# A transformer layer on one core: the output projection as three fp16 products, and a new written-out order

## The chip, the cores and the metric

The kernel runs on one core of one Trainium2 chip. What counts is the time of an execution in device microseconds. The kernel before takes 1601.32 us, the median of three runs (1599.76 to 1602.91). The trace below is of one profiled execution, taken by the hardware profiler. PE is TensorE (PEld its weight loads), DVE VectorE, ACT ScalarE, POOL GpSimd, SP SyncE, which here only issues DMAs.

## The reference

Thirty-two images of 256 x 256 become 256 tokens of width 256 each by differences of neighbouring pixels; 77 text tokens are put behind them, so an image has S = 333 rows. Then comes one transformer layer without scale or shift in its norms:

```python
h = concatenate([clip(sum(abs(conv(x))), 0, 1), txt], axis=1)      # 32 x 333 x 256
h = h + attention(layernorm(h))       # 16 heads of 16, bias -slope * |i - j|
h = h + ffn(layernorm(h))
# attention ends with: out @ W_out.T + b_out
# ffn: relu(bitlinear(x, w_fc) + gate * (x @ v.T @ fast_b.T @ u.T)) ** 2, then bitlinear with w_proj
```

The change concerns `out @ W_out.T`, the projection, and the addition of its result to h.

## The kernel before, in words

**Pipeline.** One pass of the loop (`body`, on every engine) is 16 steps. It holds the attention of one image ("own"), the projection and ffn of the image before ("prev"), the last third of the ffn's output of the one before that ("late"), q, k and v of the next image ("next") and the loading of the one after it ("load"). Passes -1 to 1 are written out ahead of the loop and four behind it; passes -1 and 0 also prepare the weights (ternary weights, scales, transposes), by the names with a star in `PREPARE`.

**Order.** `ORDER` lists for each step what happens in which order. The numbers 0, 1 and 2 are TensorE's three score units. A unit is the scores of two heads for one third of the rows; it either goes to DVE for the row maxima ("max", 2 units in an even step, 1 in an odd one) or to ACT for the exponentials ("exp"). The three units use the slots 0, 1 and 2 of PSUM in turn, so a unit can't start before the unit that last used its slot is emptied; "empty0" to "empty2" are the places at which DVE or ACT do that. The other names are pieces of work; each engine takes from the list those that it has a part in, in this order. So an engine never overtakes within its list, and what stands ahead of a piece holds it up.

**Banks.** Every piece that TensorE computes besides scores is written to one of two PSUM banks, by `BANK_OF`. TensorE waits (`fill_wait`) until the last piece in this bank is drained by ACT or DVE; these wait (`take_wait`) until it is filled.

**The pieces around the change.** pv0 to pv3 multiply probabilities with v for four heads each; ACT copies the result (`take_pv`), otok0 to otok3 transpose it and DVE divides by the sums (`head_outputs`). ont0 and ont1 transpose the heads' outputs back; ACT writes the rounded part o_normT_high (L628) and DVE the rest, o_normT_low (L862). proj0 (two thirds of the rows) and proj1 (the last) multiply them with W_out's two parts: for each of two chunks of 128 there are the products high x high, high x low and low x high, so 18 matmuls of 256 columns an image (`proj`, `split_product`, L1112). Both operands are float32r, which the trace prints as f32. DVE adds the old h at L957 and L961 into h_mid. "*norm2" is its layer norm on DVE, POOL takes the root (`make_rstd`), ACT normalizes ("*normalize2"), x2t0 and x2t1 transpose, and z, ffn0 to ffn7, the squares ("*square0" to "*square6") and y0 to y2 are the ffn. mt0 to mt3 transpose the row maxima of a group of four heads, which SP then loads into q_aug. xt0, xt1, qk0 to qk3, v01 and v2 are for the next image; q, k and v already use weights that are scaled by W_UNIT = 64 and split into two fp16 parts, and the factor is taken away where bank is read.

**SP and POOL** have orders of their own, in their `body`. SP issues per image 48 loads of q and k (`load_aug`, 12 for each of four groups), 8 of maxima (`load_max`) and 10 others, each behind its wait; a wait holds up all that follow it.

## Time and profile before

| | us |
|---|---|
| median of three runs | 1601.32 |
| the profiled execution | 1599.14 |
| its span, first to last instruction | 1597.4 |
| PE busy | 1475.7 (92%) |
| DVE busy | 1327.6 (83%) |
| ACT busy | 1132.3 (71%) |
| POOL busy | 658.1 (41%) |

Busy shares are averages over the whole span; a matmul's end is modelled and lies after the next one's start. The start of one instruction to the start of the next is the measured distance. In brackets at the end of a row stands how long the engine had been idle and what released it. "x3" means three instructions in one row.

### The profile page before, as it was taken

What the parts mean: (1) busy time and instruction counts of PE and PEld (TensorE: products, weight loads), DVE (VectorE), ACT (ScalarE), POOL (GpSimd) and SP (SyncE); (2) the same over time, 40 slices, a digit from 0 to 9 for tenths busy, and PEclk for the clock granted to TensorE, in tenths of its full rate; (3) what the DMA queues carried; (4) which work ended last, traced back from release to release, by engine and by line L of the source; (5) the groups of instructions that cost most, each with busy time, mean ns of one, the idle gap of its engine ahead of it and who ended that gap; (6) DMA issues with size and microseconds to landing.
All of it is one profiled execution on the core that took longest, in us unless ns stands there. A gap on an engine that the chain in (4) does not pass through costs nothing.

```text
span 1597.4 us, 52653 instructions
## 1 busy us (share of the span) xinstructions
PE 1475.7 (92%) x15616; PEld 959.0 (60%) x15616; DVE 1327.6 (83%) x4876; ACT 1132.3 (71%) x2700; POOL 658.1 (41%) x521
## 2 busy tenths in 40 slices
PE   4779999999999999999999999999999999999984
PEld 2446566666666666666666666666666666666653
DVE  6988888888888888888888888888888888888842
ACT  2467777777777777777777777777777777777762
POOL 3233443354454334445433444533444443344312
PEclk9799999999999999999999999999999999999998
DMA  4221222221122222122222212222221222221110
GB/s 133 66 64 36 76 75 75 74 66 52 61 74 75 75 70 69 48 64 75 74 75 65 75 49 64 75 74 75 65 74 48 64 75 74 74 66 61 37 40 17
DMA packets 120108, 105.79 MB, mean 66 GB/s; under 512 B 29988, under 2 KB 111188, under 8 KB 120072
## 3 DMA queue, kind: packets, MB, share of 16 engines
q1 hardware_dynamic: 120072, 105.33, 21.4%
q8 instruction: 20, 0.33, 0.1%
q14 instruction: 16, 0.13, 0.0%
HBM read 23.14 MB, written 10.91 MB: 21 GB/s over the span
## 4 chain that ended last, share of the span: by engine, by line
PE 53%; DVE 18%; issue 11%; ACT 9%; SPq 6%; DMA 1%; DVEq 1%; POOL 1%; ACTq 0%; POOLq 0%
PE bank L1195 12%; PE slot L1061 11%; PE bank L1238 10%; DVE slot L869 9%; PE bank L1112 6%; SPq L450 5%; PE bank L1085 4%; PE bank L1104 3%; PE bank L1122 2%; ACT xn L707 2%; PE bank L1240 2%; DVE stats L876 2%; DVE row_max L869 2%; ACT x2T_high L628 2%; PE slot L1066 1%
## 5 line engine op out<-in xcount | busy, mean ns | idle before, releaser
L869 DVE CUSTOM_DVE_ANT_0 slot<-slot,dist 128x333 f32<-128x333 f32 (+1 forms) x1536 | 735.5, 530 | 18.8 <-PE slot L1061 9.0
L662 ACT ACTIVATE probsT<-slot 128x333 f32<-128x333 f32 (+1 forms) x1536 | 581.4, 443 | 176.0 <-PE slot L1066 170.5
L1061 PE MATMUL slot<-q_aug,k_aug 62*128 62x333 f16 (+1 forms) x1536 | 245.4, 314 | 35.9 <-DMA q_aug<-max_rows 18.6
L541 POOL TENSOR_TENSOR act_T_low<-relu_T,act_T_high 128x666 fp32r<-128x666 f32 x128 | 203.4, 1601 | 132.5 <-DVE act_T_high L1002 104.7
L1061 PE MATMUL slot<-k_aug,q_aug 48*128 48x333 f16 (+1 forms) x1536 | 243.1, 312 | 11.3 <-DMA k_aug<-qk_parts 9.2
L1085 PE MATMUL bank<-probsT,v_sb 128*32 128x333 f32 (+1 forms) x3072 | 243.8, 450 | 6.2 <-DMA v_sb<-v_next 3.9
L869 DVE DVE_READ_ACCUMULATOR2_ANT row_max<- 128x1 f32 (+1 forms) x1536 | 213.5, 139 | 0.7
L578 POOL TENSOR_TENSOR x<-x,h_mid 128x768 f32<-128x768 f32 x32 | 58.0, 1814 | 350.9 <-DVE x L937 350.9
L1195 PE MATMUL bank<-w2T,act_T_high 128*128 128x256 f32 (+1 forms) x768 | 193.7, 291 | 8.2 <-DVE xT_low L862 4.3
L1066 PEld LDWEIGHTS slot<-blocks 64*128 64x128 f16 (+1 forms) x3072 | 169.6, 102 | 34.7
L1195 PE MATMUL bank<-w2T,act_T_low 128*128 128x256 f32 (+1 forms) x768 | 185.5, 280 | 0.0
L1066 PE MATMUL slot<-blocks 64*128 64x64 f16 (+2 forms) x3072 | 173.3, 187 | 0.0
L1061 PEld LDWEIGHTS slot<-q_aug,k_aug 62*128 62x128 f16 (+1 forms) x1536 | 84.3, 100 | 145.6 <-issue 121.7
L1238 PE MATMUL bank<-x2T_high,w1T_ternary 128*128 128x333 f16 x512 | 153.8, 311 | 4.5 <-ACT relu_T L622 2.2
L571 POOL TENSOR_TENSOR qk_parts<-qk,qk_parts 128x666 f16<-128x666 f32 x64 | 93.3, 1458 | 150.0 <-DVE qk_parts L974 150.0
L1238 PE MATMUL bank<-x2T_low,w1T_ternary 128*128 128x333 f16 x512 | 152.2, 308 | 0.0
L1085 PEld LDWEIGHTS bank<-probsT,v_sb 128*32 128x32 f32 (+1 forms) x3072 | 92.2, 110 | 97.7 <-issue 36.1
L1195 PEld LDWEIGHTS bank<-w2T,act_T_high 128*128 128x128 f32 (+1 forms) x768 | 133.4, 174 | 22.8 <-DVE xT_low L862 11.3
L589 POOL TENSOR_TENSOR h_bias<-h_new,bias_bc 128x768 f32<-128x768 f32 x32 | 58.3, 1823 | 203.6 <-DMA h_old<-h_bias 203.6
L1195 PEld LDWEIGHTS bank<-w2T,act_T_low 128*128 128x128 f32 (+1 forms) x768 | 133.9, 174 | 0.0
L1061 PEld LDWEIGHTS slot<-k_aug,q_aug 48*128 48x128 f16 (+1 forms) x1536 | 82.0, 100 | 66.5 <-issue 40.4
L651 ACT ACTIVATE oT<-bank 128x333 f32<-128x333 f32 x128 | 57.7, 451 | 89.1 <-PE bank L1085 89.1
(146 smaller groups left out, 2896.5 us busy)
## 6 DMA issues: line engine op xcount, KB each, us to landing
v_sb<-v_next SPq DMA_DIRECT2D x32, 768.0 KB, 3.7
q_aug<-qk_parts SPq DMA_DIRECT2D x768, 20.8 KB, 1.9
k_aug<-qk_parts SPq DMA_DIRECT2D x768, 20.8 KB, 1.9
h_old<-h_bias SPq DMA_DIRECT2D x32, 384.0 KB, 2.6
imgA<-x_dram SPq DMA_DIRECT2D x32, 256.0 KB, 2.7
out_dram<-x SPq DMA_DIRECT2D x32, 256.0 KB
imgB<-x_dram SPq DMA_DIRECT2D x32, 128.0 KB, 2.4
q_aug<-max_rows SPq DMA_DIRECT2D x256, 2.6 KB
```

Source lines behind the costliest of these rows:

```text
L450: sp.dma_start(aug[row:row + HD, 2 * g:2 * g + 2, :], qk_parts[lo + 32 * a:lo + 32 * a + 32, part, n, :]).then_inc(aug_loaded[g], 16)
L541: pool.tensor_tensor(act_T[1][:, m:m + 2, :], relu_T[:, m:m + 2, :], act_T[0][:, m:m + 2, :].bitcast(F32), ALU.subtract).then_inc(squares_ ...
L571: pool.tensor_tensor(qk_parts[:, 1, two, :], qk[:, two, :], qk_parts[:, 0, two, :], ALU.subtract).then_inc(low_ready, 1)
L589: pool.tensor_tensor(h_bias[:, :, :], h_new[:, :, :], bias_bc[:, 1:2, :].to_broadcast([P, NT, D]), ALU.add).then_inc(h_bias_ready, 1)
L662: last = act.activation(probsT[0:rows(t), h % RING, t, :], slot[k][0:rows(t), i, 0:S], ACT.Exp, scale=slope(h) / UNIT)
L869: last = dve.tensor_tensor_reduce(slot[k][0:rows(t), i, 0:S], slot[k][0:rows(t), i, 0:S], dist[0:rows(t), (2 - t) * P:(2 - t) * P + S], 1. ...
L1061: last = pe.matmul(slot[k][0:rows(t), a, 0:S], lhs, rhs, start=True, stop=(what == "max"))
L1066: last = pe.matmul(slot[k][0:rows(t), a, first:end], blocks[at, n, 0:rows(t)], blocks[at, 2, 0:end - first], start=False, stop=(n == 1))
L1085: last = pe.matmul(ps[32 * j:32 * j + 32, 0:S], v_sb[0:rows(u), u, h, :], probsT[0:rows(u), h % RING, u, :], start=(u == 0), stop=(u == NT ...
L1112: last = pe.matmul(dst, lhs(a, c), rhs(b, c), start=(c == 0 and (a, b) == products[0]), stop=(c == n - 1 and (a, b) == products[-1]))
L1195: last = pe.matmul(ps[0:rows(n), 0:D], act_T[part][:, m, n * P:n * P + rows(n)], w2T[:, m, :], start=(m == 0 and part == 0), stop=(m == NM ...
L1238: pe.matmul(ps[:, 0:S], w1T[:, c, n * P:(n + 1) * P], x2T[part][:, c, 0:S], start=(c == 0 and part == 0), stop=False)
```

## The change

W_out's two parts and the two parts of the heads' outputs become fp16. W_out is multiplied by 64 before it is split, as W_qkv is, and DVE multiplies by 1/64 where it adds h: one `scalar_tensor_tensor` in place of one `tensor_tensor`, for proj0 and proj1. The number of matmuls and their shapes stay. `ORDER` and `BANK_OF` are written anew in all steps; SP loads v before the maxima of mt1 and the text before those of mt3; POOL does the sum of edges and the low part of the second half of q and k before h_bias.

```diff
 ORDER = {
-    0: [0, 1, "empty1", "empty0", 2, "pv3", "empty2", "xt0", "xt1"],
-    1: [0, "*scales1", 1, 2, "*tern0", "empty0", "empty1", "empty2", "otok3", "y2"],
-    2: [0, 1, "empty0", 2, "empty1", "mt1", "qk0", "empty2", "ont1", "*scales2"],
-    3: [0, 1, "*tern1", "empty1", "*split", 2, "empty0", "qk1", "*high0", "empty2", "proj0", "*proj0", "*lowu"],
-    4: [0, 1, "empty0", "empty1", 2, "empty2", "qk2", "proj1", "pv0"],
-    5: [0, "*proj1", 1, "*norm2", "*wo", "empty0", 2, "empty2", "qk3", "empty1", "mt2"],
-    6: [0, "w2t0", "empty0", 1, "*tern2", 2, "empty2", "empty1", "otok0", "v01", "*normalize2"],
-    7: [0, 1, "empty1", "empty0", "x2t0", "x2t1", 2, "*tern3", "empty2", "scale2", "*split"],
-    8: [0, 1, "empty0", "empty1", "ut0", 2, "z", "*edges", "pv1", "mt3", "empty2"],
-    9: [0, 1, "empty0", "w1t0", 2, "*high1", "empty1", "w1t1", "ffn0", "ffn1", "empty2", "v2"],
-    10: [0, 1, "ut1", "*square0", 2, "empty1", "empty0", "empty2", "ffn2", "ffn3"],
-    11: [0, 1, "empty0", "*square2", "w2t1", "empty1", "low_bv", "ffn4", "*split", "ffn5", 2, "w1t2", "empty2",
-        "*round2", "*square4", "otok1"],
-    12: [0, "ffn6", "w2t2", "empty0", 1, 2, "empty2", "ffn7", "empty1", "mt0"],
-    13: [0, 1, "*square6", "empty0", "empty1", 2, "*round6", "empty2", "*norm1", "pv2"],
-    14: [0, 1, "empty0", 2, "empty2", "y0", "empty1", "w2t3", "w1t3", "otok2"],
-    15: [0, 1, "empty1", "empty0", 2, "empty2", "*split", "y1", "ont0", "*normalize1"],
+    0: [0, "empty0", 1, 2, "empty1", "empty2", "xt0", "pv3"],
+    1: [0, 1, "*scales2", 2, "empty1", "empty0", "xt1", "y2", "empty2", "otok3", "*wo"],
+    2: [0, 1, "*scales1", "empty0", 2, "mt1", "empty2", "empty1", "qk0", "ont1"],
+    3: [0, "empty0", "*proj0", 1, "qk1", 2, "empty1", "empty2", "*high0", "*split"],
+    4: [0, "empty0", "proj0", "proj1", 1, "*lowu", 2, "empty1", "empty2"],
+    5: [0, "mt2", "empty0", "pv0", "*tern0", "*norm2", 1, 2, "empty2", "qk2", "empty1", "otok0"],
+    6: [0, 1, "ut0", "empty0", "*normalize2", 2, "*tern1", "empty2", "empty1", "qk3", "*tern2", "v01"],
+    7: [0, 1, "empty0", "empty1", "x2t0", "x2t1", "*high1", 2, "*split", "*proj1", "empty2"],
+    8: [0, 1, 2, "empty0", "empty1", "scale2", "empty2", "*edges", "z", "pv1"],
+    9: [0, 1, "w1t0", "empty0", "w2t0", 2, "empty2", "empty1", "ffn0", "ffn1"],
+    10: [0, 1, "low_bv", "mt3", "empty1", "empty0", "v2", "*square0", "otok1", 2, "empty2", "ffn2", "ffn3", "w2t1"],
+    11: [0, 1, "empty1", "*tern3", "empty0", 2, "*square2", "empty2", "*split", "*round2", "ffn4", "ffn5"],
+    12: [0, "w2t2", 1, 2, "empty1", "*square4", "empty0", "empty2", "ffn6", "ut1", "ffn7", "*square6"],
+    13: [0, "empty0", 1, 2, "w1t1", "empty1", "empty2", "mt0", "*round6", "pv2"],
+    14: [0, 1, 2, "w1t2", "*norm1", "empty0", "empty2", "empty1", "ont0", "y0"],
+    15: [0, 1, "*normalize1", 2, "empty1", "*split", "empty0", "otok2", "empty2", "y1", "w1t3", "w2t3"],
 }
@@ BANK_OF
-    "xt0 otok3 mt1 ont1 proj0 proj1 mt2 v01 x2t1 ffn1 mt3 ffn3 ffn5 ffn6 ont0 pv2 mt0 otok2 low_bv w1t0 w1t1 w2t0 w2t1 w2t2 z ut1".split(),
-    "pv3 y2 xt1 qk0 qk1 qk2 pv0 otok0 qk3 x2t0 ffn0 pv1 ffn2 otok1 v2 ffn4 ffn7 y0 y1 w1t2 scale2 w1t3 w2t3 ut0".split(),
+    "xt0 xt1 otok3 qk0 qk1 proj1 pv0 otok0 v01 x2t1 ffn1 ffn2 v2 ffn4 ffn6 ont0 mt0 otok2 scale2 w2t1 z".split(),
+    "pv3 y2 mt1 ont1 proj0 qk2 mt2 qk3 x2t0 ffn0 pv1 mt3 otok1 ffn3 ffn5 ffn7 pv2 y0 y1 low_bv w1t0 w1t1 w1t2 w1t3 w2t0 w2t2 w2t3 ut0 ut1".split(),
@@
-        wo = pair("wo", [P, NC, D])
+        wo = pair("wo", [P, NC, D], F16)
-        o_normT = pair("o_normT", [P, NC, SP3])
+        o_normT = pair("o_normT", [P, NC, SP3], F16)
@@ SP body
                 if has("own", it):
-                    load_max("mt1", 1, it)
                     step_taken(sp, "v2", it, back=1)
...
                     sp.dma_start(v_sb[:, :, :, :], v_next[:, :, :, :]).then_inc(v_loaded, 16)
+                    load_max("mt1", 1, it)
...
-                if has("own", it):
-                    load_max("mt3", 3, it)
                 if has("load", it):
                     wait_alone(sp, xn_ready, it + 2)
                     wait_alone(sp, h_bias_ready, it + 2)
                     load_text(it + 2)
+                if has("own", it):
+                    load_max("mt3", 3, it)
@@ POOL body
                     make_rstd(1, it - 1)
+                if has("load", it):
+                    sum_edges(it + 2)
                 if has("next", it):
+                    low_part(nxt, 1)
                     if has("own", it):
                         wait_alone(pool, h_old_loaded, it * 16 + 16)
                     pool.tensor_tensor(h_bias[:, :, :], h_new[:, :, :],
...
-                if has("load", it):
-                    sum_edges(it + 2)
-                if has("next", it):
-                    low_part(nxt, 1)
@@ DVE
-                    step(split(wo, wo_raw, everything))
+                    step(dve.tensor_scalar(wo[0][everything], wo_raw, W_UNIT, None, ALU.mult))
+                    step(dve.scalar_tensor_tensor(out=wo[1][everything], in0=wo_raw, scalar=W_UNIT, in1=wo[0][everything],
+                                                  op0=ALU.mult, op1=ALU.subtract))
@@ proj0 (proj1 alike)
-                    take(name, it, lambda ps: dve.tensor_tensor(
-                        h_mid[:, 0:2, :].rearrange("p t d -> p (t d)"), ps[:, :],
-                        h_old[:, 0:2, :].rearrange("p t d -> p (t d)"), ALU.add))
+                    take(name, it, lambda ps: dve.scalar_tensor_tensor(
+                        out=h_mid[:, 0:2, :].rearrange("p t d -> p (t d)"), in0=ps[:, :], scalar=1.0 / W_UNIT,
+                        in1=h_old[:, 0:2, :].rearrange("p t d -> p (t d)"), op0=ALU.mult, op1=ALU.add))
```

## Rows read from the trace of the kernel before

**Rows 1.** The page's busy time of each engine, with its share of the span.

```profile
PE 1475.7 (92%) x15616; PEld 959.0 (60%) x15616; DVE 1327.6 (83%) x4876; ACT 1132.3 (71%) x2700; POOL 658.1 (41%) x521
```

**Rows 2.** Windows, one steady stretch: busy us by engine (instructions), clock, DMA share, GB/s.

```profile
746.60:793.20 46.60, 44.92 (x487) 29.36 (x486) 40.21 (x151) 34.91 (x84) 20.27 (x17) 1.00 0.22 68
```

**Rows 3.** The line that drains proj0: duration ns min/median/max, first and last start.

```profile
L957 DVE TENSOR_TENSOR h_mid<-bank,h_old x32: 682/684/693, 114.0 to 1560.7; 128x512 f32<-128x512 f32 x32
```

**Rows 4.** Timeline of PE, one pass: start us, length us, instruction, idle time before.

```profile
763.86 0.55 PE L1104 MATMUL bank<-ident,xn 128*128 128x128 f32 x3
...
765.06 0.32 PE L1061 MATMUL slot<-q_aug,k_aug 62*128 62x333 f16 x2
...
779.82 0.32 PE L1061 MATMUL slot<-k_aug,q_aug 48*128 48x333 f16 x2
...
780.88 0.55 PE L1122 MATMUL bank<-ident,oT 128*128 128x128 f32 x3
...
784.41 0.30 PE L1061 MATMUL slot<-k_aug,q_aug 48*128 48x333 f16 x2
785.30 0.32 PE L1061 MATMUL slot<-q_aug,k_aug 62*128 62x333 f16 x2 [0.59 <-DMA q_aug<-max_rows]
...
786.02 0.30 PE L1227 MATMUL bank<-x2T_high,z_weights 128*32 128x333 f16 x1
...
797.54 0.32 PE L1061 MATMUL slot<-q_aug,k_aug 62*128 62x333 f16 x2
...
808.21 0.32 PE L1061 MATMUL slot<-k_aug,q_aug 48*128 48x333 f16 x2
...
808.80 1.89 PE L1085 MATMUL bank<-probsT,v_sb 128*32 128x333 f32 x24
```

**Rows 5.** Timeline of PE: proj0's first, second and last, v01's first and last matmul.

```profile
772.22 0.36 PE L1112 MATMUL bank<-wo_high,o_normT_high 128*128 128x256 f32 x1
772.41 0.28 PE L1112 MATMUL bank<-wo_low,o_normT_high 128*128 128x256 f32 x1
...
773.59 0.28 PE L1112 MATMUL bank<-wo_high,o_normT_low 128*128 128x256 f32 x1
...
781.27 0.27 PE L1112 MATMUL bank<-wqkv_high,xT_high 128*128 128x256 f16 x1
...
782.47 0.27 PE L1112 MATMUL bank<-wqkv_high,xT_low 128*128 128x256 f16 x1
```

**Rows 6.** Groups by line, weight loads: busy us, mean ns of one, idle time before.

```profile
L1112 PEld LDWEIGHTS bank<-wo_high,o_normT_high 128*128 128x128 f32 x192 | 36.2, 188 | 8.8 <-DVE o_normT_low L862 2.5 <-DVE h_mid L957 1.6
...
L1112 PEld LDWEIGHTS bank<-wqkv_high,xT_high 128*128 128x128 f16 x192 | 19.1, 100 | 9.8 <-ACT relu_T L622 7.8
```

**Rows 7.** Groups by line on DVE: the row maxima, one head each, and v's drain.

```profile
L869 DVE CUSTOM_DVE_ANT_0 slot<-slot,dist 128x333 f32<-128x333 f32 (+1 forms) x1536 | 735.5, 530 | 18.8 <-PE slot L1061 9.0 <-DVE w_nat L800 0.6
...
L904 DVE SCALAR_TENSOR_TENSOR v_next<-bank,bias_bc 128x512 f32<-128x512 f32 x64 | 35.7, 558 | 9.0 <-PE bank L1112 6.9 <-issue 0.3 <-DVE w_nat L800 0.2
```

**Rows 8.** Timeline of ACT in the same pass.

```profile
781.52 1.57 ACT L707 ACTIVATE x<-h_mid,shift,rstd 128x256 f32<-128x256 f32 x3
...
784.71 0.77 ACT L662 ACTIVATE probsT<-slot 77x333 f32<-77x333 f32 x2
...
786.88 1.05 ACT L655 ACTIVATE edges<-edges 128x1024 f32<-128x1024 f32 x1
...
796.75 0.75 ACT L701 ACTIVATE act_T_high<-relu_T 128x666 fp32r<-128x666 f32 x1
```

**Rows 9.** Timeline of SP in the same pass: loads issued.

```profile
774.76 2.51 SPq L450 DMA_DIRECT2D q_aug<-qk_parts  x4
...
782.59 1.33 SPq L457 DMA_DIRECT2D q_aug<-max_rows  x2
```

**Rows 10.** Timeline of POOL: h_bias, then sum of edges and low part, then image tokens.

```profile
787.02 1.82 POOL L589 TENSOR_TENSOR h_bias<-h_new,bias_bc 128x768 f32<-128x768 f32 x1 [6.40 <-DMA h_old<-h_bias]
...
791.72 1.91 POOL L564 TENSOR_SCALAR h_new<-edges 128x512 f32<-128x512 f32 x1
```

More of the change, by code:

```diff
@@ L745, in step @@
                 dve.wait_ge(dve_step, steps[0])
-            def split(parts, src, where):
-                step(dve.tensor_copy(parts[0][where], src))
-                return dve.tensor_tensor(parts[1][where], src, parts[0][where].bitcast(F32), ALU.subtract)
             everything = (slice(None), slice(None), slice(None))
@@ L860, in take_low @@
                 k = BANK_OF[name]
-                high_part = parts[0][:, c, :].bitcast(F32) if parts is o_normT else parts[0][:, c, :]
-                dve.tensor_tensor(parts[1][:, c, :], bank[k][:, 0:SP3], high_part, ALU.subtract).then_inc(drained[k], 1)
+                dve.tensor_tensor(parts[1][:, c, :], bank[k][:, 0:SP3], parts[0][:, c, :], ALU.subtract).then_inc(
+                    drained[k], 1)
             def maxima(n, p, t, k, second):
@@ L956, in take_general @@
                         wait_alone(dve, y_summed, it - 1)
-                    take(name, it, lambda ps: dve.tensor_tensor(
-                        h_mid[:, 0:2, :].rearrange("p t d -> p (t d)"), ps[:, :],
-                        h_old[:, 0:2, :].rearrange("p t d -> p (t d)"), ALU.add))
+                    take(name, it, lambda ps: dve.scalar_tensor_tensor(
+                        out=h_mid[:, 0:2, :].rearrange("p t d -> p (t d)"), in0=ps[:, :], scalar=1.0 / W_UNIT,
+                        in1=h_old[:, 0:2, :].rearrange("p t d -> p (t d)"), op0=ALU.mult, op1=ALU.add))
                 if name == "proj1":
-                    take(name, it, lambda ps: dve.tensor_tensor(h_mid[:, 2, :], ps[:, 0:D], h_old[:, 2, :], ALU.add))
+                    take(name, it, lambda ps: dve.scalar_tensor_tensor(
+                        out=h_mid[:, 2, :], in0=ps[:, 0:D], scalar=1.0 / W_UNIT, in1=h_old[:, 2, :], op0=ALU.mult,
+                        op1=ALU.add))
                 if kind == "ffn" and n % 2:
```

## The prediction

> **What bounds the kernel now.** I read the busy table of the page first. TensorE's matmuls are busy 92% of the span, VectorE 83%, ScalarE 71% [rows 1]. Then one window of the steady middle: in 46.6 us PE is busy 44.92, DVE 40.21, ACT 34.91, POOL 20.27, at a granted clock of 1.00 [rows 2]. The drain of proj0 comes once an image: 32 times from 114.0 to 1560.7, so 46.7 us per image [rows 3]. TensorE sets that period, but it isn't full of work: a matmul's modelled end lies after the start of the next, so short waits hide in "busy". Only the distance from one start to the next shows them.
>
> Read so, the three score units of a step need 0.59 us when nothing holds them (step 0, 808.21 to 808.80) and took 1.61 in step 8 (784.41 to 786.02, with 0.59 shown as waiting for the row maxima's DMA) [rows 4]. Over 16 steps the units took 13.1 us (48 units; step 1 begins at 765.06, step 0 at 808.21) where 16 unhindered steps need some 10; about 0.4 more lies in the two transposes of xn, which took 1.20 together (763.86 to 765.06) [rows 4]. With smaller delays at the general products I put TensorE's own work at 42.6 us an image and its waiting at 4.1. So two things can be won: a shorter product, at most its own length, and the 4.1 us, which depend on the order alone.
>
> **The change, part by part.**
>
> The product. proj0 has twelve matmuls of 256 columns; their starts run from 772.22 to 773.59, 1.37 us; v01, the same shape in fp16, from 781.27 to 782.47, 1.20 us [rows 5]. Inside, the pace is (773.59 - 772.41)/10 = 0.118 against 0.109; the rest is the first gap, 0.19 [rows 5]. So proj0 saves 0.17. proj1, half as long, saves 5 x 0.009 = 0.05 and up to 0.04 of its first gap. I take 0.25 an image, 8 us in 32. Bounds: the pace alone, 16 x 0.009 = 0.14 (4.6 us); with both first gaps whole, 0.32 (10 us). The mean durations of one matmul would have shown nothing: they are latencies, not paces.
>
> The weight loads differ more, 188 ns for wo's operand against 100 for wqkv's [rows 6], but starts lie 0.118 apart while a load takes 0.188, so loads overlap and don't set the pace by their length; this is a rival below.
>
> The drains. h_mid becomes a multiply and add in one instruction. The trace has none of this shape, but v_next's has the same operands: mean 558 ns over equal numbers with 512 and 256 columns [rows 7]; h_mid of 512 columns now takes 684 [rows 3], so nothing, within 0.02 us either way. The splits of o_norm write fp16 as xT's do: nothing. The weight's own preparation is once: nothing, but it moves into an early step of the first pass, where DVE has most of the other preparations too; those are dealt out over other steps without a change in their sum. I take 0 and keep 4 us either side for the first two passes. The tail loses about 1 us: otok3 now follows y2 on TensorE, where the last image's chain waits for it; that is in these 4.
>
> The order: waits that go. (1) xt1 moves from step 0 to step 1, and into bank 0. It no longer waits for ScalarE to empty pv3's bank: 0.36 [rows 4]. Next late would be bank 0 itself, emptied on DVE behind two maxima units; a unit is two heads of 735.5/1536 = 0.48, so 0.96 [rows 7]; TensorE meanwhile has pv3 and three score units, so it comes in time. (2) Step 8. ScalarE starts the three normalisations at 781.52, behind exponentials and copies that its order puts ahead; then come x2T's copies and the exponentials that empty a slot, from 784.71 to 785.48, and only after them unit 2 can start [rows 8]. In the new order the normalisations stand ahead of the exponentials of step 6 and of qk3, while TensorE does qk3 and v01 before it needs x2. I reckon 0.65 left of the 1.0 here and 0.3 in step 7. (3) Step 6, whose units take 1.06 (779.82 to 780.88) because one waits behind norm2 on DVE [rows 4]: pv0 and qk2 now cover norm2, 0.15 of 0.46 left.
>
> The order: waits that come. (4) mt2 in step 5 takes bank 1, which proj0 fills just before; DVE empties it only behind the maxima of step 4 (0.96) and its own 0.68: 0.4, and 0.15 for pv0 behind proj1. (5) "*edges" stands ahead of z on ScalarE, 1.05 us [rows 8]; ffn0 waits for z: 0.3, where step 9 now waits about as long for DVE. (6) mt0 in step 13 takes bank 0 from ffn6, whose relu stands behind the two activations of "*square4", 0.75 each [rows 8]: 0.35. (7) 0.3 in small ones at v2, ffn6 and the slots.
>
> Sum: 0.65 + 0.15 + 0.55 + 0.3 + 0.35 + 0.3 = 2.3 us of waits an image. That is far under 4.1, but I don't take the difference: reckoning the old order by the same queue sums (each engine's items in order, each bank and slot freed by its last reader) gives 2.45, not 4.1, because every handover costs more than I put down. So I compare like with like: 2.3 against 2.45, 0.15 us an image. Scaled by 4.1/2.45 it would be 0.25. The ends: 0.9 won, if handovers cost the new order only half of what they cost the old one (half of 4.1 - 2.3); 0.5 lost, if the waits that come stand (1.2 without (5), which replaces one of its size) and only xt1's 0.36 and step 6's 0.31 go. I take 0.15, from the reckoning whose error lies on both sides.
>
> SyncE's queue. Its twelve loads of group 0 start at 774.76 and mt2's pair follows at 782.59 [rows 9]; the maxima let TensorE go at 785.30, 10.5 us after the start [rows 4, 9]. mt2 is made earlier on TensorE, but its load stays behind these twelve, so an earlier mt2 alone wins nothing. From the score of step 3, which frees them, to step 8 I reckon 10.4 us, so this wait is hidden in (2) and about equally late.
>
> Whole: (0.25 + 0.15) x 30 full images = 12 us. The profiled execution took 1599.14 us (span 1597.4), 2.2 under the median of 1601.32; 1599.14 - 12 = 1587 for such a one, 1589 for the median.
>
> **Rivals.**
>
> Order wins as drawn (faster by more): the waits of (1), (2) and (3) go at their traced size and the ones that come are covered; about 1 us an image on top of the product, 30 x 1.25 = 38 us, 1564. For it: steps 0, 6, 7 and 8 hold 2.1 of the 4.1 us. Against it: DVE has 40.2 of 46.6 busy, so a wait removed from TensorE tends to come back at DVE's next slot. 21%.
>
> The order takes the product's gain back: 0.4 us less of waits won than forecast, which lies within the ends above; time within 3 us of before. 10%.
>
> A new late transfer (slower): mt3's load. Now it is issued ahead of the text load, and the exponentials of group 3 need it in step 12, at 797.54 [rows 4]. In the new order SyncE first waits for h_bias, and POOL makes h_bias behind the sum of edges and the low part of q and k: 4.70 for the three (787.02 to 791.72) [rows 10], behind "*edges", 1.05 [rows 8]. With an estimated 0.4 for issuing the text and 2.7 from issue to release (782.59 to 785.30), the chain is 8.9 us from the start of "*edges"; at 786.88 that is 795.8, so 1.7 spare by the old clock, some 0.6 by my reckoning of the new. Beyond that every us is paid once an image. At 1.6 late it costs 1.0, less 0.4: +18 us, 1619. 14%. For it: four engines in series. Against it: the spare time.
>
> The bank waits (4) and (6) larger than reckoned by 0.7 together, 0.3 net: 1610. 10%.
>
> The product doesn't speed up (fp16 at 0.118): only 0.15 x 30 = 4.5, 1597. 3%; v01 speaks against it.
>
> The weight loads of wo cost their full difference: 18 x 0.088 = 1.6 us an image, 50 us in all, 1550. For it: the two durations [rows 6]. Against it: proj0's starts, which leave 0.009 a matmul to win. 2%. The Trainium skill (TensorE: Matmul & The Clock Gate, section Weight-path perf modes) says that a full 128-column weight which is not fp32 is loaded by a faster path, and that the measured factor is about 2; the trace agrees with that for the load, 188 to 100, and not for the pace of the products.
>
> **How the numbers follow.** Forecast 1589, own range 1577 to 1597: 40%. Order wins 21%, weight loads 2%, no faster product 3%: faster by over 0.2% (3.2 us, what a measurement of this kernel can tell) together 66%. Same 10%. Slower 14 + 10 = 24%. The range takes in the centres of both sides with some of their spread: 1558 to 1620, which leaves out about one in ten at either end.
>
> **What would show it.** Starts of proj0's matmuls 0.109 apart, 1.20 from first to last: the product. The distance between drains of proj0 in the middle at 46.3: the sum. A score unit of step 12 held by the row maxima's DMA: the late transfer. mt2 waiting for h_mid and mt0 for a relu: (4) and (6). The prediction is wrong if the middle's period rises, or falls below 45.6.

## The result, and the profile after

The kernel after takes 1573.57 us, the median of four runs (1572.33 to 1574.31); the kernel before took 1602.12 beside it (four runs, 1599.76 to 1604.27). The ratio is 0.983, with a 95% interval of 0.9812 to 0.9848: 28.5 us faster. The forecast was 12 us, 1589, with 1577 to 1597 as its own range; the time lies outside that and inside the wide range. The profiled execution took 1573.33, its span 1571.5.

The busy table of the page after, to be read beside [rows 1]:

```profile
PE 1446.3 (92%) x15616; PEld 949.4 (60%) x15616; DVE 1319.3 (84%) x4876; ACT 1125.7 (72%) x2700; POOL 650.9 (41%) x521
```

No share moved by more than one per cent: 26 us of span went, and the table doesn't say from where. The drains of proj0 do, once an image [rows 3]: in the steady middle 26 distances took 1215.4 us before and take 1188.0 after, so the period fell from 46.75 to 45.69 and 27.4 us went there. The first passes, the last images and the tail together became 1.5 longer (27.4 less the 25.9 of span).

Two marks on TensorE divide an image so that everything found below falls into place: mt1's first matmul in step 2 and ffn0's in step 9. The windows between them, first from ffn0 to the next mt1 (steps 9 to 15, 0 and 1), then from mt1 to ffn0 (steps 2 to 8), before:

```profile
742.51:769.05 26.54, 26.19 (x274) 17.26 (x270) 22.34 (x84) 19.25 (x48) 11.75 (x9) 1.00 0.13 33
769.05:789.26 20.21, 18.88 (x219) 12.21 (x218) 18.01 (x68) 15.81 (x39) 8.67 (x8) 1.00 0.34 113
```

and after (length, then busy PE, PEld, DVE, ACT, POOL, clock, DMA share, GB/s):

```profile
729.24:755.17 25.93, 25.48 (x273) 17.52 (x273) 22.10 (x83) 19.33 (x48) 12.83 (x11) 1.00 0.11 29
755.17:774.93 19.76, 18.44 (x216) 11.54 (x215) 17.95 (x69) 15.52 (x38) 7.41 (x7) 1.00 0.37 122
```

The first stretch lost 0.61 us. There PE is busy 0.98 of the time, DVE 0.85: TensorE's own stretch, in which a wait that goes is won. The second lost 0.45. There PE, DVE and ACT are busy 0.93, 0.91 and 0.79, and hand over to each other all the time. DVE's busy time stayed (18.01 and 17.95); its idle time fell from 2.20 to 1.81.

**The first stretch** holds steps 0 and 1. PE's timeline before has these rows besides the one of xt0 in [rows 4]:

```profile
764.58 0.55 PE L1104 MATMUL bank<-ident,xn 128*128 128x128 f32 x3 [0.17 <-ACT oT L651]
...
765.71 0.55 PE L1122 MATMUL bank<-ident,oT 128*128 128x128 f32 x3
766.41 0.35 PE L1195 MATMUL bank<-w2T,act_T_high 128*77 128x256 f32 x1 [0.15 <-DVE xT_low L862]
...
769.05 0.22 PE L1096 MATMUL bank<-ident_half,max_parts 128*8 128x128 f16 x1
```

and after:

```profile
748.94 0.55 PE L1101 MATMUL bank<-ident,xn 128*128 128x128 f32 x3
749.42 1.90 PE L1082 MATMUL bank<-probsT,v_sb 128*32 128x333 f32 x24
...
751.90 0.55 PE L1101 MATMUL bank<-ident,xn 128*128 128x128 f32 x3
752.21 0.36 PE L1192 MATMUL bank<-w2T,act_T_high 128*77 128x256 f32 x1
...
754.15 0.49 PE L1119 MATMUL bank<-ident,oT 128*128 128x128 f32 x3
754.57 0.32 PE L1058 MATMUL slot<-k_aug,q_aug 48*128 48x333 f16 x2
755.17 0.31 PE L1093 MATMUL bank<-ident_half,max_parts 128*8 128x128 f16 x3
```

From start to next start, the two transposes of xn took 1.20 before (763.86 to 765.06) and take 0.48 + 0.31 = 0.79; otok3 with the handover behind it took 0.70 (765.71 to 766.41), because y2 stood for xT's low part, and takes 0.42. Together 0.69 us, which is the stretch's gain and a little more.

**The second stretch** holds the product. Its pace is as forecast; three of proj0's matmuls after, the first, second and twelfth:

```profile
758.66 0.27 PE L1109 MATMUL bank<-wo_high,o_normT_high 128*128 128x256 f16 x1
758.77 0.27 PE L1109 MATMUL bank<-wo_low,o_normT_high 128*128 128x256 f16 x1
...
759.86 0.27 PE L1109 MATMUL bank<-wo_high,o_normT_low 128*128 128x256 f16 x1
```

1.20 us from first to last, 0.109 each, against 1.37 [rows 5]. But who waits for it? The groups by line give DVE's drain of proj0, first before, then after; behind the bar are busy us, mean ns, and DVE's idle time ahead of all 32, with its cause:

```profile
L957 DVE TENSOR_TENSOR h_mid<-bank,h_old 128x512 f32<-128x512 f32 x32 | 21.9, 685 | 2.8 <-PE bank L1112 2.7
```

```profile
L952 DVE SCALAR_TENSOR_TENSOR h_mid<-bank,h_old 128x512 f32<-128x512 f32 x32 | 21.9, 685 | 2.8 <-PE bank L1109 2.8
```

2.8 us in 32 images. Before, all of it lies ahead of the drains of the first and the last three images (1.94 in the last alone), after, ahead of the last one. In every steady image it is 0.00: VectorE comes to the product late and finds it ready. It could be seen before the change that a shorter product shortens no wait there. Near the end of the stretch, step 8 after (PE):

```profile
770.20 0.32 PE L1058 MATMUL slot<-k_aug,q_aug 48*128 48x333 f16 x2
771.38 0.32 PE L1058 MATMUL slot<-q_aug,k_aug 62*128 62x333 f16 x2 [0.86 <-DMA q_aug<-max_rows]
...
771.58 0.32 PE L1058 MATMUL slot<-k_aug,q_aug 48*128 48x333 f16 x2
```

The wait for the maxima's DMA didn't go, as (2) had it; at 0.86 it is longer than before [rows 4]. But it isn't what ends the stretch. ffn0's first row, 3.55 us later:

```profile
774.93 0.30 PE L1235 MATMUL bank<-x2T_high,w1T_ternary 128*128 128x333 f16 x1 [0.15 <-DVE z_parts L927]
```

ffn0 follows z's low part on VectorE. From v01's drain at 768.74 to there VectorE has no gap above 0.15 us, and ScalarE had made its own part of z 0.40 before VectorE took it up.

### The profile page after: what moved, and what is told of

It reads as the page before. It is cut to its first block, busy times and chain, and to the rows that moved or that the text cites. A ratio compares the mean times of both kernels' runs of the same rounds, so it can differ in the third digit from the quotient of the medians.

```text
span 1571.5 us, 52654 instructions
## 1 busy us (share of the span) xinstructions
PE 1446.3 (92%) x15616; PEld 949.4 (60%) x15616; DVE 1319.3 (84%) x4876; ACT 1125.7 (72%) x2700; POOL 650.9 (41%) x521
## 4 chain that ended last, share of the span: by engine, by line
PE 48%; SPq 20%; DVE 15%; issue 9%; DMA 3%; ACT 3%; POOL 1%; DVEq 0%; POOLq 0%; ACTq 0%
SPq L449 13%; PE bank L1192 11%; PE slot L1058 8%; PE bank L1082 8%; DVE slot L864 7%; PE bank L1235 5%; PE bank L1109 5%; SPq L456 4%; PE bank L1101 3%; DMA q_aug<-max_rows 3%; PE bank L1119 2%; DVE row_max L864 2%; PE bank L1093 2%; DVE relu_T L963 2%; PE bank L1237 1%
## 5 line engine op out<-in xcount | busy, mean ns | idle before, releaser
L864 DVE CUSTOM_DVE_ANT_0 slot<-slot,dist 128x333 f32<-128x333 f32 (+1 forms) x1536 | 736.4, 529 | 41.2 <-PE slot L1058 25.9
L555 POOL TENSOR_TENSOR edges<-edges 128x512 f32<-128x512 f32 x32 | 40.7, 1272 | 242.5 <-ACT edges L653 242.5
```

What stands on the lines that cost most here:

```text
L864: last = dve.tensor_tensor_reduce(slot[k][0:rows(t), i, 0:S], slot[k][0:rows(t), i, 0:S], dist[0:rows(t), (2 - t) * P:(2 - t) * P + S], 1. ...
```

## The experiments

All times are medians; a ratio, with its 95% interval, is to the kernel before as it ran beside that kernel (medians of 1599.4 to 1602.1). The table gives the steady image, each number a mean over 16 images between 400 and 1200 us of the trace: ffn0 to mt1, mt1 to ffn0, and their sum, the period.

| kernel | ffn0 to mt1 | mt1 to ffn0 | period | time, us |
|---|---|---|---|---|
| before | 26.54 | 20.21 | 46.75 | 1602.12 |
| after | 25.92 | 19.77 | 45.69 | 1573.57 |
| e1_old_order_fp16 | 26.53 | 20.21 | 46.75 | 1597.00 |
| e2_new_order_f32r | 25.92 | 19.76 | 45.68 | 1572.51 |
| e3_xt1_back | 26.70 | 19.86 | 46.56 | 1591.01 |
| h5_steps_0_1 | 28.63 | 20.41 | 49.04 | 1667.19 |
| j1_steps_0_1_norm1 | 27.02 | 20.44 | 47.46 | 1623.12 |
| j3_norm1_early | 26.54 | 20.20 | 46.75 | 1598.72 |
| f1_v_first | 26.56 | 20.21 | 46.76 | 1602.20 |
| h1_norm_early | 26.54 | 20.24 | 46.78 | 1602.26 |
| h2_norm_late | 25.92 | 20.26 | 46.17 | 1587.21 |
| f5_one_issue_more | 25.94 | 20.20 | 46.14 | 1585.27 |
| f2_images_late | 25.92 | 19.76 | 45.68 | 1572.78 |
| e4_mt2_other_queue | 25.92 | 20.84 | 46.76 | 1603.36 |
| g1_images_by_pool | 25.92 | 20.84 | 46.76 | 1606.03 |
| h4_images_by_pool_split | 25.97 | 20.53 | 46.50 | 1592.63 |
| k2_high0_act | 25.91 | 19.64 | 45.55 | 1569.55 |
| k1_high0_act_images_late | 25.92 | 19.62 | 45.54 | 1563.18 |
| k3_high0_act_first | 25.92 | 19.62 | 45.55 | 1562.70 |
| k4_high0_act_first_f32r | 25.92 | 19.62 | 45.54 | 1561.70 |

### Product or order

e1 is the kernel before with the fp16 product and nothing else of the change (order, banks and queues old). e2 is the kernel after with float32r back (W_out unscaled, DVE's drain a plain addition again):

```diff
-        wo = pair("wo", [P, NC, D], F16)
-        o_normT = pair("o_normT", [P, NC, SP3], F16)
+        wo = pair("wo", [P, NC, D])
+        o_normT = pair("o_normT", [P, NC, SP3])
```

> The fp16 product alone, in the order and banks of the kernel before. Theory A (the product as forecast, 0.25 us an image): about 1594, period 46.5. Theory B (the product is worth more than its pace, because the blocks of proj0 and proj1 shortened from 2.59 to 2.10 us an image in the changed kernel): 0.35 to 0.5 us an image, 1587 to 1591, period 46.25 to 46.4. Theory C (a product that ends earlier only waits earlier in the old order): within 3 us of 1602.

> The new order, banks and queues with the float32r product, its weight not scaled. Theory A: 0.25 us an image slower than the changed kernel, about 1582, period 45.95. Theory B: 1584 to 1589, period 46.05 to 46.2; the order alone is then worth 0.55 to 0.7 us an image, four times the forecast 0.15. Theory C: the order is all of it, 1574, period 45.7.

e1: 0.9986 (0.9976 to 0.9996), period unchanged. e2: 0.9829 (0.9806 to 0.9853), the kernel after's time and period. So the product is worth nothing in the steady image, in either order, and the order with its queues is the whole gain. e1's 2.5 us weren't taken apart: its trace is of the slowest of its executions, 1603.44 us, and there the middle is as before. On TensorE proj0 and proj1 together take 0.3 less in e1, of which 0.16 reach the next piece (pv0 starts 12.28 behind xt0 before, 12.12 in e1). Where that goes is seen in e1. DVE drains proj0 at 774.00, 10.43 behind xt0 (763.57); before it was 10.44 (774.30 less 763.86). TensorE keeps its lead of 0.16 up to step 6, where a unit's slot comes free from VectorE. That unit's row before, and in e1:

```profile
780.43 0.32 PE L1061 MATMUL slot<-q_aug,k_aug 62*128 62x333 f16 x2 [0.29 <-DVE row_max L869]
```

```profile
780.13 0.32 PE L1065 MATMUL slot<-q_aug,k_aug 62*128 62x333 f16 x2 [0.45 <-DVE row_max L871]
```

The wait grew by 0.16, and the unit starts 16.57 behind xt0 before and 16.56 in e1.

### Steps 0 and 1

e3 is the kernel after with these two steps as before; h5 the kernel before with them as after; j1 is h5 with "*normalize1" earlier too, and j3 that alone.

```diff
 e3 (from after), banks of pv3, xt0, otok3 and y2 exchanged:
-    0: [0, "empty0", 1, 2, "empty1", "empty2", "xt0", "pv3"],
+    0: [0, "empty0", 1, 2, "empty1", "empty2", "pv3", "xt0", "xt1"],
-    1: [0, 1, "*scales2", 2, "empty1", "empty0", "xt1", "y2", "empty2", "otok3", "*wo"],
+    1: [0, 1, "*scales2", 2, "empty1", "empty0", "empty2", "otok3", "y2", "*wo"],
 j1 (from before, xt1 in bank 0), h5 without the last pair, j3 the last pair alone:
+    0: [0, "empty0", 1, 2, "empty1", "empty2", "xt0", "pv3"],
+    1: [0, "*scales1", 1, 2, "*tern0", "empty1", "empty0", "xt1", "y2", "empty2", "otok3"],
-    15: [0, 1, "empty1", "empty0", 2, "empty2", "*split", "y1", "ont0", "*normalize1"],
+    15: [0, 1, "*normalize1", "empty1", "empty0", 2, "empty2", "*split", "y1", "ont0"],
```

> The changed kernel with only steps 0 and 1 as before: pv3, xt0, xt1, then otok3 ahead of y2 (pv3 and y2 in bank 0, xt0 and otok3 in bank 1, so that the banks still alternate). Theory A (xt1 behind pv3's drain and y2 behind xt1's are traced at 0.36 and 0.28 and nothing else covers them): 0.5 to 0.65 us an image slower, 1589 to 1593, period 46.2 to 46.35. Rival (a wait removed at TensorE comes back at DVE's next slot, so it was worth little): within 5 us of 1574.

> The kernel before, with steps 0 and 1 alone laid out as in the kernel after: xt0 ahead of pv3, xt1 in step 1 and in bank 0, otok3 behind y2. Theory (the period is a loop through TensorE, ScalarE and VectorE from step 0 to step 8, and most of the gain is in these two steps, since undoing them cost 0.87 of 1.06): the period falls from 46.75 by 0.5 to 0.9, 15 to 26 us. Rival (the gain needs the other steps too, step 8 above all, which is as it was here): less than 0.3 an image, under 9 us.

> The kernel before, with steps 0 and 1 laid out as in the kernel after, and with the normalisations of the next image's tokens put ahead of step 15's exponentials (they wait there for nothing: GpSimd's shift is ready 3.9 us before they start), so that xt0 ahead of pv3 finds its rows. Theory (the gain of the new order is the waits of xt1 and otok3 in steps 0 and 1, 0.8 us an image, once nothing new stands in their place): period from 46.75 down by 0.6 to 0.9, 17 to 27 us, about 1577. Rival 1 (other steps' waits take it back, as VectorE and ScalarE did with the shorter product): under 0.3. Rival 2: SyncE's loads of group 0 keep the period, as they start 10.5 us before step 8's unit in both kernels: under 0.3, with the wait for the maxima's DMA in step 8 grown by as much.

> The kernel before, with the normalisations of the next image's tokens ahead of step 15's exponentials and nothing else: the control to the last. All theories: no change, period 46.7 to 46.8, since xt0 stands behind pv3 here.

e3 gives 17 of the 28 us back: 0.9957 (0.9942 to 0.9972), with 0.78 more in TensorE's own stretch and 0.09 in the other. Its rows show the old waits again, xt1 0.17 behind ScalarE, y2 0.15 behind xT's low part.

The other way round it failed, twice. h5 is slower than before: 1.0414 (1.0385 to 1.0443). xt0 without pv3 ahead of it waits for its rows:

```profile
745.80 0.54 PE L1104 MATMUL bank<-ident,xn 128*128 128x128 f32 x3 [1.69 <-ACT xn L707]
```

j1 takes that wait away and is still at 1.015 (1.0133 to 1.0167), because the next one in the queue appears, ont0's bank:

```profile
775.42 0.55 PE L1104 MATMUL bank<-ident,xn 128*128 128x128 f32 x3 [0.69 <-DVE o_normT_low L862]
```

j3 changes nothing (0.9998, 0.9983 to 1.0012), as expected. So my expectation for h5 and j1 was wrong: the layout of steps 0 and 1 is worth its 0.7 only together with what the new order does in steps 13 to 15 ("*normalize1" early, ont0 in step 14). That rests on e3 and on these two waits; a kernel with just those pieces moved wasn't run. In h5 and j1 GpSimd also holds up the rounding "*high1" on VectorE in step 9 (last section). The same hold stands in f1 and h1, where the period is within 0.03 of before, so it doesn't explain these losses.

### SyncE's queue

f1 is the kernel before with v ahead of mt1 in SyncE's order, as in the kernel after; f5 the kernel after with one DMA more there; f2 with the images' loads in a place where SyncE was idle.

```diff
 f1 (from before):
+                    sp.dma_start(v_sb[:, :, :, :], v_next[:, :, :, :]).then_inc(v_loaded, 16)
                     load_max("mt1", 1, it)
-                    sp.dma_start(v_sb[:, :, :, :], v_next[:, :, :, :]).then_inc(v_loaded, 16)
 f5 (from after):
-                sp.dma_start(imgA[:, :, 0:IMG], img.rearrange("(t p) c -> p t c", p=P)).then_inc(images_loaded, 16)
+                for t in range(2):
+                    sp.dma_start(imgA[:, t, 0:IMG], img[t * P:(t + 1) * P, :]).then_inc(images_loaded, 16)
 f2 (from after), in place of load_images(it + 2) at the start of the pass:
                     load_max("mt0", 0, it)
+                    wait_alone(sp, edges_ready, it + 3)
+                    load_images(it + 3)
```

> The kernel before, with one thing of the new one: SyncE loads v ahead of the maxima of mt1, all else as it was. Theory (SyncE's queue is part of the loop that sets the period): in the kernel before, SyncE stands 0.78 us for ScalarE's copy of mt1 with v behind it; with v first it has 0.5 to 0.8 us less from the loads of group 3 to those of mt2, so the period falls from 46.75 by 0.3 to 0.8, 8 to 24 us in all, about 1583. Rival (SyncE's wait is hidden and the gain is TensorE's written order alone): no change, period 46.75, within 3 us of the kernel before.

> The kernel after, with the first of the four image loads cut into two of half the size: the same bytes, one more instruction on SyncE ahead of mt2's load (0.55 us by the neighbours). Theory (SyncE's queue in the loop): the period rises from 45.69 by 0.35 to 0.6, some 10 to 17 us. Rival (TensorE's order alone sets the period): nothing, within 3 us of the kernel after.

> The kernel after, with the image's four loads taken a place earlier in SyncE's queue: behind mt0's, ahead of the loads of group 3, where SyncE stood 1.50 us for the scores of step 15; they take 2.3 us there. Theory (SyncE's queue in the loop): 2.3 us less stand between the loads of group 3 and mt2's, but these start 0.8 later, so the loop through SyncE is at least 1.5 shorter; the next limit (ScalarE's exponentials free step 8's unit 2 only 0.20 us after the maxima's DMA frees unit 1) leaves 0.2 to 0.9 of it: period 44.8 to 45.5, 5 to 24 us less than after. Rival (TensorE's order alone): no change against the kernel after.

f1: 1.0013 (0.9999 to 1.0027), nothing. In step 8 the unit that waits for the maxima's DMA starts 0.28 earlier (15.97 behind mt1 for 16.25), but the next one waits for ScalarE instead and starts at 16.58 as before. f5: 0.9901 (0.9873 to 0.993), period up 0.45. f2: 0.9814 (0.9781 to 0.9847), nothing against after. So I was wrong to call this queue the loop that sets the period; it is close to it. The extra DMA takes 0.51 us of SyncE's time and costs 0.45, so there was 0.06 to spare. The place is not mt2's load, which I had in mind, but mt1's: a unit of step 4 waits for it. That unit in the kernel after, 5.62 behind mt1, and in f5, 6.25 behind:

```profile
760.79 0.32 PE L1058 MATMUL slot<-q_aug,k_aug 62*128 62x333 f16 x2
```

```profile
767.38 0.32 PE L1059 MATMUL slot<-q_aug,k_aug 62*128 62x333 f16 x2 [0.62 <-DMA q_aug<-max_rows]
```

In f2 the loads of group 0 start 1.2 us earlier, and step 8 no longer waits for mt2's; ScalarE's exponentials stand next. Step 8 and ffn0 in f2:

```profile
771.15 0.32 PE L1061 MATMUL slot<-q_aug,k_aug 62*128 62x333 f16 x2
...
772.02 0.32 PE L1061 MATMUL slot<-k_aug,q_aug 48*128 48x333 f16 x2 [0.49 <-ACT probsT L663]
...
775.55 0.30 PE L1238 MATMUL bank<-x2T_high,w1T_ternary 128*128 128x333 f16 x1 [0.15 <-DVE z_parts L930]
```

The first of these units starts 0.87 earlier than in the kernel after, the second 0.20, and ffn0 not at all: 19.76 behind mt1 in both. All of VectorE's 68 instructions between the marks stand within 0.01 us of where they stood. Neither wait of step 8 was on the way to ffn0; VectorE's work was.

### The place of the normalisations

h2 is the kernel after with "*normalize2" at the end of step 6; h1 the kernel before with it early, and f1's order of v.

```diff
 h2 (from after):
-    6: [0, 1, "ut0", "empty0", "*normalize2", 2, "*tern1", "empty2", "empty1", "qk3", "*tern2", "v01"],
+    6: [0, 1, "ut0", "empty0", 2, "*tern1", "empty2", "empty1", "qk3", "*tern2", "v01", "*normalize2"],
 h1 (from before):
-    6: [0, "w2t0", "empty0", 1, "*tern2", 2, "empty2", "empty1", "otok0", "v01", "*normalize2"],
+    6: [0, "w2t0", "empty0", "*normalize2", 1, "*tern2", 2, "empty2", "empty1", "otok0", "v01"],
```

> The kernel after, with the normalisations put back to the end of step 6, behind qk3 and v01. Theory (as for the last): period up from 45.69 by 0.4 to 0.9, 12 to 25 us. Rival: no change.

> The kernel before, with the normalisations of h_mid moved ahead of the exponentials and of v01 in step 6, as the kernel after has them, and with v ahead of mt1 in SyncE's queue (which alone changed nothing). Theory (the loop goes through norm2, its root, the normalisations, x2T's copies and the exponentials that free step 8's unit 2): period down by 0.2 to 0.6, 6 to 18 us. Rival (that place isn't on the loop, or the exponentials that now come later hold step 7's units as long): no change, or slower by up to 0.3.

h2: 0.9922 (0.9898 to 0.9947); 0.49 us an image is lost, as much as the second stretch had won. x2's transposes wait 0.51 for ScalarE, and behind them VectorE, which doesn't wait there in the kernel after:

```profile
775.98 1.02 DVE L856 TENSOR_TENSOR x2T_low<-bank,x2T_high 128x384 f16<-128x384 f32 x2 [0.47 <-ACT x2T_high L626]
```

So the early place of the normalisations is worth what it spares VectorE. h1: 1.0019 (1.0005 to 1.0033), no gain: in step 8 one unit waits 0.26 for the maxima's DMA and the next 0.28 for ScalarE. In the kernel before VectorE waits only 0.02 at that place, so there was nothing of this to win. Nor did ScalarE get there sooner: it works from pv0's copy at 778.10 to step 8's exponentials at 785.48 with 0.22 us of idle time, and in h1 the normalisations start 0.79 earlier but x2's copies 0.04 later.

### Work given to GpSimd

e4 is the kernel after with mt2's two loads issued by GpSimd, g1 with the images' loads issued there behind make_rstd(1), h4 is g1 with "*split" ahead of "*high0" in step 3.

```diff
 e4:
+                    for a in range(2):
+                        pool.dma_start(q_aug[HALF * a + KLIN:HALF * a + KMAX, 4:6, :],
+                                       max_rows[4 * a:4 * a + 4, 0, :]).then_inc(max_loaded[2], 16)
 g1, in place of SyncE's:
+                    wait_alone(pool, edges_ready, it + 3)
+                    load_images(pool, it + 3)
```

> The changed kernel with the two loads of mt2's maxima issued by POOL behind the root of the second norm instead of by SP behind twelve loads of q and k. Theory A (the unit of step 8 waits 0.86 us for this load, and nothing else is as late): period 44.9, about 1550. Rival B (ScalarE's exponentials of step 7 empty the slot of the next unit at the same time, so the wait only changes its name): period 45.5 to 45.7, 1568 to 1574. Rival C (POOL's own issue holds up the normalisation or h_bias): slower than 1574.

> The kernel after, with the image's four loads issued by GpSimd behind the root of norm2, where it stood idle 7.6 us, instead of by SyncE. Theory (SyncE's queue in the loop): 2.3 us less for SyncE in each image; the next limit leaves 0.2 to 0.9 of it, period 44.8 to 45.5 (1550 to 1568). Rival 1 (TensorE's order alone): no change, 1573. Rival 2: GpSimd's issuing holds VectorE up, as an operation of GpSimd did in the run before (1.43 in place of 0.17 us): slower than after.

> The kernel after, with the images loaded by GpSimd as in the run that took 1606, and in step 3 the row maxima's split ahead of the rounding of q and k, so that VectorE's split doesn't start beside GpSimd's low part, which that rounding lets go. Theory (the 1.26 us by which VectorE's split is held beside GpSimd are the whole loss of that run): the split takes 0.17 again, period 45.6 to 45.7 (about 1573), since with SyncE eased the loop through ScalarE stands. Rival (issuing on GpSimd itself costs the time): period stays near 46.76.

e4: 1.0022 (1.001 to 1.0034); g1: 1.0035 (1.0022 to 1.0048). Both lose 1.07 an image, all of it between mt1 and ffn0, and neither answers the question it was made for, because of one instruction of VectorE. In e4, DVE's and POOL's timeline:

```profile
771.25 1.43 DVE L893 SCALAR_TENSOR_TENSOR max_parts<-row_max,max_parts 128x12 f16<-128x12 f32 x1
```

```profile
771.21 1.45 POOL L569 TENSOR_TENSOR qk_parts<-qk,qk_parts 128x666 f16<-128x666 f32 x1 [2.98 <-DVE qk_parts L975]
```

and in the kernel after:

```profile
759.79 0.17 DVE L889 SCALAR_TENSOR_TENSOR max_parts<-row_max,max_parts 128x12 f16<-128x12 f32 x1
```

```profile
759.83 1.45 POOL L570 TENSOR_TENSOR qk_parts<-qk,qk_parts 128x666 f16<-128x666 f32 x1 [3.06 <-DVE qk_parts L971]
```

0.17 us where VectorE starts 0.04 ahead of GpSimd, 1.43 where it starts 0.04 behind. Up to this instruction VectorE's rows stand where they do in the kernel after; the next one comes 1.09 later in e4 and g1 (5.97 behind mt1 for 4.88), and so do all that follow up to z's low part, 1.08 or 1.09 later. h4 has 0.17 there again, and 0.9955 (0.9942 to 0.9968): better than g1, but not the 1573 expected. Its images take 46.1 to 46.4, two of the 16 about 48. "*high0" comes later in it, with all of VectorE's work behind it 0.42 to 0.43 later, and mt2's loads, issued at 780.70 between GpSimd's four (779.29 to 781.80), let TensorE go at 784.54, 3.84 behind the issue instead of 2.70. Whether GpSimd's loads are the cause of that wasn't tried by itself.

### Shorter loops

k2 gives "*high0" to ScalarE, idle 1.63 us at that place; k1 is k2 with f2's images; k3 is k1 with "*high0" ahead of step 3's exponentials of unit 2; k4 is k3 with the float32r product.

```diff
 k2, in ScalarE's body, and taken out of VectorE's:
+                        elif name == "*high0" and has("next", it):
+                            for j in range(2):
+                                step_taken(act, f"qk{j}", it)
+                            act.activation(qk_parts[:, 0, 0:2, :], qk[:, 0:2, :], ACT.Copy).then_inc(high_ready, 1)
 k3:
-    3: [0, "empty0", "*proj0", 1, "qk1", 2, "empty1", "empty2", "*high0", "*split"],
+    3: [0, "empty0", "*proj0", 1, "qk1", 2, "empty1", "*high0", "empty2", "*split"],
```

> The kernel after, with the rounding of the first half of q and k ("*high0", 0.51 us on VectorE) given to ScalarE, which stands idle 1.63 us at that place. Theory (two loops of the same length set the period: one through VectorE in steps 3 to 6 and ScalarE in 6 to 8, one through SyncE's queue): the first gets 0.3 to 0.5 shorter, the second doesn't, so the period falls by at most 0.1. Rival (VectorE's loop alone): down by 0.3 to 0.5, to 45.2 to 45.4.

> The same, and the image loads in SyncE's idle place too, which alone brought nothing. Theory (two loops): both are shorter now, period down from 45.69 by 0.3 to 0.5, 8 to 14 us less than the kernel after (1560 to 1565). Rival (VectorE's loop alone): the same time as the run without the image loads moved. Rival (a third limit, ScalarE's unbroken work from pv0's copy to step 8): no gain in either.

> The run of 1563.18 (images loaded in SyncE's idle place, "*high0" on ScalarE), with "*high0" ahead of the exponentials of step 3's last unit instead of behind them. There the loads of group 0 started 0.09 us after ScalarE's rounding ended, 0.76 later than they could, and step 8 still stood 0.49 us for the maxima's DMA. Theory (two loops, and the one through the loads of group 0 is the longer again): period from 45.54 down by 0.2 to 0.5, 6 to 14 us, 1549 to 1557. Rival (a third limit, ScalarE's unbroken work from pv0's copy to step 8): within 0.1 of 45.54.

> The same, with the projection's product in float32r as in the kernel before. Theory (TensorE's product lies beside VectorE's work of steps 3 to 5, whose end sets the next step): still no difference above 0.1 in the period, under 3 us. Rival (with the other two loops eased, TensorE's own length counts): 0.2 to 0.25 longer an image, 6 to 8 us.

k2: 0.9808 (0.9789 to 0.9827), 0.14 an image, which is what VectorE's work lost: without "*high0" the split starts only 0.15 earlier (4.16 behind mt1 for 4.31), because it then stands 0.15 for the maxima ahead of it. k1: 0.9778 (0.9761 to 0.9794), with the same period as k2; its further 6 us come from the first passes (the third drain of proj0 is at 206.7 against 212.8), so in the steady image the two loops together gave 0.15 where 0.3 to 0.5 was expected. k3: 0.976 (0.9739 to 0.9781), period unchanged. Step 8 in k1, then step 8 and ffn0 in k3:

```profile
764.51 0.32 PE L1063 MATMUL slot<-q_aug,k_aug 62*128 62x333 f16 x2 [0.49 <-DMA q_aug<-max_rows]
```

```profile
765.14 0.32 PE L1063 MATMUL slot<-k_aug,q_aug 48*128 48x333 f16 x2 [0.45 <-ACT probsT L663]
...
768.67 0.30 PE L1240 MATMUL bank<-x2T_high,w1T_ternary 128*128 128x333 f16 x1 [0.15 <-DVE z_parts L934]
```

The DMA's wait is gone, and as long a wait for ScalarE's exponentials stands behind it. The rival of the expectation held in its number, but not in its cause: ScalarE has its part of z ready 18.18 behind mt1 in k1 and 17.89 in k3, and VectorE takes it up at 18.97 in both; ffn0 follows at 19.62.

So one engine sets the second stretch in all these kernels, VectorE: 1.09 more of its time cost 1.07 (e4), 0.15 less won 0.14 (k2), and what moved only the waits in step 8 moved nothing (f2, k3). k4: 0.9757 (0.9731 to 0.9783), no difference from k3: the product counts for nothing here either. k1, k3 and k4 beat both kernels, by 10 to 12 us and 37 to 38 us, and can't be told apart from each other.

## Why the prediction was right in its sign and wrong in its size

- **The product, 0.25 us an image.** The pace, 0.109, is right, and on TensorE the product became shorter by 0.3, 0.16 of it at the next piece (e1). The step that failed is to put it on the path whole. It lies beside VectorE's work of steps 3 to 6; VectorE's idle time ahead of its drain, 0.00 in the steady images, was the row to look for. Measured: 0.00 in e1, e2 and k4.
- **The order, 0.15 us an image.** Measured 1.06. The step that failed is the subtraction of 2.3 from 2.45: both were sums over all 16 steps, as if each wait counted alike. In the stretch that TensorE sets, waits count in full (0.69 went, 0.61 was won); between mt1 and ffn0 VectorE's work sets the time, and a wait of TensorE counts there only as far as it makes VectorE stand.
- **The sign** came right by the smaller term: of the 0.40 forecast 0.25 was the product, worth nothing. As far as it rested on that term it was luck.
- **(1) xt1, 0.36:** 0.41, and 0.28 more at otok3 and y2, which the sum didn't have. Only 0.08 came in their place.
- **(2) and (3):** step 6's wait is gone, as said. Step 8's is not (0.86 for the DMA), but it weighs nothing (f2). That the normalisations come early is worth 0.49 (h2).
- **(4) mt2 and pv0, 0.55:** they came. pv0 waits 0.17 for h_mid, and mt2 starts 0.45 behind the start of its unit (761.23 to 761.68), where 0.24 is usual: 0.4 in all.
- **(5) ffn0, 0.3:** 0.15, for z's low part on VectorE; ScalarE, which (5) named, had its part ready 0.40 before VectorE took it up, so the cause was another. **(6) 0.35:** step 13 has a wait of 0.39, but a unit's, for VectorE's row maxima, and none of mt0 for a relu: right in size, wrong in cause.
- **SyncE's queue "about equally late":** the group's start to the unit is 10.5 in both (760.84 to 771.38). The wait shows (0.86), where the forecast had it hidden behind ScalarE's; it costs nothing all the same (f2). What the sum didn't have is mt1's load in the same queue, with 0.06 to spare at step 4 (f5).
- **The tail and the first passes, 4 either side:** 1.5 longer.
- **The rivals.** "Order wins as drawn" was nearest: its 1.0 of order is close to the 1.06 measured, its product isn't near, and 38 - 8 = 30 us would have been near. Part of that is luck too, as it counted step 8's wait, which stayed, and not the 0.28 at otok3 and y2. The late load of mt3 didn't appear, and the weight loads cost nothing.
- **Sums that don't come out:** 16 x 0.59 is 9.4, not some 10; both first gaps whole make 0.30, not 0.32; and the two ends, 0.9 won and 0.5 lost with the product's 0.25, make 1567 to 1609, where the own range is 1577 to 1597. The measured time lies between those ends.
- **What would show it:** the 0.109 was seen; the period at 45.69 instead of 46.3 was the sign against the forecast, 0.09 above the bound that I had set for "wrong".

Why the kernel before's second stretch is exactly as long with any single relief (e1, f1, h1, j3) is seen on VectorE too: z's low part ends 18.61 to 18.65 behind mt1 in all five, and the last unit ahead of ffn0 waits 0.18 for VectorE in all five. Before:

```profile
788.94 0.34 PE L1061 MATMUL slot<-q_aug,k_aug 62*77 62x333 f16 x2 [0.18 <-DVE row_max L869]
```

What stays open is whether less work on VectorE would shorten that stretch in the old order, and which other pieces of the new order, besides the early normalisations, spare VectorE its idle time; no kernel for either was run.

## What to carry to other kernels

Before a shorter instruction is entered in the sum, look at the idle time of its reader: a reader that comes late makes it worth nothing. Divide a period by the engine that sets each part before adding up waits, and look at what ends the part: in one that VectorE sets, waits taken from TensorE won nothing, and a queue with 0.06 us to spare cost nearly the whole length of one more load. A piece of an order that wins in its place may lose alone, since what made room for it stands elsewhere.

## What the runs showed of the hardware

A small VectorE instruction was held for as long as an operation of GpSimd ran, 1.43 us in place of 0.17, when that began 0.04 us ahead of it (e4 and g1); the rounding of q and k took 1.38 to 1.55 in place of 0.51 in the same way beside the sum of edges, in f1, h1, h5 and j1. The Trainium skill (SBUF — State Buffer, section Who interferes with whom) says that the two engines share a port pair as an exclusive lock, and that the order of issue decides who blocks; VectorE's rows agree, in both orders; GpSimd's operation took 1.45 in either.

In h5, with 1.69 us of idle TensorE in each image, pv3 behind it ran at the lower of the two clock levels, 1.2 GHz (granted 0.51), in 9 of the 26 images between 256 and 1482 us, and at 2.4 in the others. The same 24 matmuls in two images (length, busy, clock as the windows give them):

```profile
697.83:699.65 1.82, 1.82 (x25) 0.68 (x24) 1.06 (x4) 0.49 (x1) 0.00 (x0) 1.00 0.14 33
746.28:749.77 3.49, 3.49 (x26) 0.99 (x26) 1.06 (x4) 0.49 (x1) 0.00 (x0) 0.51 0.14 35
```

So a wait of 1.69 cost another 1.67 there, which no reckoning from queues contains.
